# Two-layer graph attention on one core: who writes the second tile's edges into the PSUM, and what TensorE does meanwhile

**Profiler page.** How to read it: one execution, slowest core, us unless ns; L and a number is a source line. 1 busy time by engine, 2 the same in 40 slices (tenths; PEclk the granted TensorE clock), 3 DMA queues, 4 the chain that set the end, 5 groups by cost and what they waited for, 6 DMA issues and landing times.

```text
span 1671.3 us, 37801 instructions
## 1 busy us (share of the span) xinstructions
PE 1417.2 (85%) x13278; PEld 603.4 (36%) x13278; DVE 1548.8 (93%) x1583; ACT 1491.7 (89%) x1552; POOL 896.9 (54%) x663
## 2 busy tenths in 40 slices
PE   5888888888888888888888888888888886899997
PEld 3222222222222222222222222222222235899997
DVE  6899999999999999999999999999999999777775
ACT  4899999999999999999999999999999996778874
POOL 1666666666666667666666676666666742000000
PEclk8899999999999999999999999999999998899999
DMA  5111111111111211111112111111121103888774
GB/s 175 41 53 49 52 51 50 54 54 52 53 49 51 77 50 51 51 52 52 50 51 76 50 50 51 52 52 50 51 75 50 51 27 108 299 272 318 273 273 144
DMA packets 50528, 148.04 MB, mean 89 GB/s; under 512 B 6784, under 2 KB 15488, under 8 KB 50464
## 3 DMA queue, kind: packets, MB, share of 16 engines
q1 hardware_dynamic: 50464, 147.17, 27.1%
HBM read 144.13 MB, written 2.62 MB: 88 GB/s over the span
## 4 chain that ended last, share of the span: by engine, by line
PE 37%; DVE 37%; issue 22%; DVEq 2%; ACT 0%; POOL 0%; DMA 0%; SPq 0%; POOLq 0%; ACTq 0%
DVE big L1017 34%; PE ps L675 14%; PE ps L539 11%; PE ps L546 5%; PE ps L560 5%; DVEq L1015 2%; PE ps L612 1%; PE ps L510 0%; DVE big L1205 0%; DVE fifth L1237 0%; DVEq L1017 0%; DMA big<-xT 0%; DVE big L1208 0%; DVE y_sum L1211 0%; POOL fifth L442 0%
## 5 line engine op out<-in xcount | busy, mean ns | idle before, releaser
L1017 DVE SCALAR_TENSOR_TENSOR big<-ps,low_d,fifth 128x1024 f32<-128x1024 f32 x1024 | 1232.4, 1276 | 33.0 <-PE ps L546 32.5
L729 ACT ACTIVATE big<-big,w_exp 128x1024 f32<-128x1024 f32 x1024 | 1151.9, 1144 | 80.2 <-DVE big L1017 52.7
L560 PE MATMUL ps<-big,h_tile 128*32 128x256 f32 x8192 | 629.7, 391 | 3.6 <-POOL h_tile L456 3.6
L546 PE MATMUL ps<-q_rows,pick_sb 24*128 24x512 bf16 x2048 | 399.6, 387 | 164.7 <-DVE big L1017 162.5
L442 POOL TENSOR_TENSOR fifth<-fifth,adj_in 128x1024 f32<-128x1024 f32 x128 | 325.7, 2565 | 387.7 <-DVE fifth L912 352.2
L546 PEld LDWEIGHTS ps<-q_rows,pick_sb 24*128 24x128 bf16 x2048 | 96.2, 91 | 639.5 <-DVE big L1017 554.5
L560 PEld LDWEIGHTS ps<-big,h_tile 128*32 128x32 f32 x8192 | 175.6, 108 | 230.3 <-issue 190.0
L449 POOL TENSOR_TENSOR rest<-rest 128x1024 bf16<-128x1024 f32 x128 | 242.9, 1898 | 10.0
L447 POOL TENSOR_TENSOR rest<-adj_in 128x1024 f32<-128x1024 f32 x128 | 242.3, 1893 | 0.0
L675 PE MATMUL ps<-fifth,big 128*128 (+1 forms) x2048 | 230.4, 276 | 5.5 <-DVE big L1298 5.5
L675 PEld LDWEIGHTS ps<-fifth,big 128*128 128x128 f32 x2048 | 230.2, 193 | 5.6 <-DVE big L1298 5.6
(11 more groups left out here) (141 smaller groups left out, 289.3 us busy)
## 6 DMA issues: line engine op xcount, KB each, us to landing
adj_in<-adjT SPq DMA_DIRECT2D x128, 512.0 KB, 4.0
agg<-adjT SPq DMA_DIRECT2D x128, 512.0 KB, 5.2
z_wide<-z_inv_rows SPq DMA_DIRECT2D x32, 128.0 KB, 4.6
big<-xT SPq DMA_DIRECT2D x4, 512.0 KB, 5.5
adj_in<-x SPq DMA_DIRECT2D x4, 512.0 KB, 4.3
out<-big SPq DMA_DIRECT2D x8, 256.0 KB, 6.1
big<-pick SPq DMA_DIRECT2D x1, 512.0 KB, 8.0
q_rows<-big SPq DMA_DIRECT2D x24, 16.0 KB
```

The source lines that it names most:

```text
L546: last = nc.tensor.matmul(z_ps[:, q, b, :], pick_sb[b * HP:b * HP + QT, h, :], q_rows[b * HP:b * HP + QT, ib * IB + b * HALF:ib * IB + (b ...
L560: last = nc.tensor.matmul(acc[c * HP:(c + 1) * HP, g, b, half * QUART:(half + 1) * QUART], h_tile[:, q, g * HG + c, :], weights[:, q, g * ...
L729: nc.scalar.activation(weights[:, q, h, :], weights[:, q, h, :], ACT.Exp, scale=w_exp[:, h:h + 1]).then_inc(weight_ready, 1)
L1017: nc.vector.scalar_tensor_tensor(out=weights[:, q, h, :], in0=z_ps[:, q, :, :].rearrange("p b n -> p (b n)"), scalar=low_d[:, bass.ds((jt ...
```

**Timings so far.**

| | us |
|---|---|
| median of three runs | 1674.24 (1673.19 to 1674.6) |
| the profiled execution's own time | 1673.11 |
| its span | 1671.3 |
| DVE busy | 1548.8 (93%) |
| ACT busy | 1491.7 (89%) |
| PE busy | 1417.2 (85%) |
| POOL busy | 896.9 (54%) |
| one score pass (DVE L1017) | 1.276 mean, 1024 of them |
| one Exp (ACT L729) | 1.144 mean, 1024 of them |
| one Abs (ACT L704) | 1.042 mean, 130 of them |
| one no-edge pass (DVE L912) | 0.682 mean, 130 of them |
| one subtraction (POOL L442) | 2.565 mean, 128 of them |
| one bf16 parts pass (POOL L447, L449) | 1.893, 1.898 mean, 128 of each |

**Reference program.**

```python
# first layer, H = 8, D = 16, ALPHA = 0.2
h = (x @ W.T).reshape(n, H, D)
a_src = jnp.einsum('nhd,hd->nh', h, attn_src)
a_dst = jnp.einsum('nhd,hd->nh', h, attn_dst)
attn = a_src[:, None, :] + a_dst[None, :, :]
attn = attn + adj_matrix[:, :, None] * edge_W[:, 0] + edge_b
attn = jnp.where((adj_matrix > 0)[:, :, None], attn, -jnp.inf)
attn = jnp.where(attn >= 0, attn, ALPHA * attn)
attn = jax.nn.softmax(attn, axis=1)
h_out = jnp.einsum('ijh,jhd->ihd', attn, h).reshape(n, H * D)
y = relu(layernorm(h_out @ fuse_W.T + fuse_b) * ln_g + ln_b)
x = layernorm(x + y)
# second layer
logits = where(adj != 0, adj * (x @ H_v)[None, :], lowest)
x = layernorm(x + softmax_over_edges(logits) @ x)
```

**Patch.** The second tile of a pair (q = 1) gets its edges into the PSUM by one ScalarE pass from the f32 tile, times 4 (`raw_b`), issued after the pair before has made its last score and ahead of that pair's last Exp; TensorE makes them for the first tile only. In slot 1 TensorE now issues the first four late gathers of the pair before ahead of its wait for ScalarE's pass and of the head; the other four stay in slots 5 to 8. For the second tile GpSimd makes the no-edge pass (a tensor_scalar) and takes over the table for the other sign: it multiplies the edges by 5 (`fives`) and adds that to the no-edge table, which replaces one Abs of ScalarE; one pair of passes for bf16 parts goes. VectorE keeps the no-edge pass of the first tile. Some semaphores are merged.

```diff
 AGG0 = 2
 SC0 = 2
 QUART = HALF // 2
-LATE = {s: (s - 1,) for s in range(1, 9)}
+LATE = {s: (s - 1,) for s in range(5, 9)}
 EARLY = {9: (0,), 10: (1,), 11: (2,), 12: (3,), 13: (4, 5), 14: (6, 7)}
 
 
...
 
                 for r in range(AHEAD):
                     sp.wait_ge(neg_ready, kk * AHEAD + r + 1)
-                    sp.wait_ge(adj_mm, kk * AHEAD + r + 1)
+                    sp.wait_ge((adj_mm, raw_copied)[r % 2], kk * AHEAD + r + 1)
                     sp.dma_start(adj_in[:, r, :], adjT[bass.ds(kk * (AHEAD * P) + r * P, P), :]).then_inc(adj_arrived[r], 16)
 
             def z_rows_of(v, ib):
...
         def _(pool):
 
             pool.sem_inc(agg_n_ready, NG)
+            pool.sem_inc(signs_b_ready, 1)
+            nc.gpsimd.memset(five_col[:, :], 1.0 / ALPHA).then_inc(zeroed, 1)
             nc.gpsimd.memset(h_tile[:, :, :, :], 0.0).then_inc(zeroed, 1)
             nc.gpsimd.memset(src_cols[:, :], 0.0).then_inc(zeroed, 1)
             nc.gpsimd.memset(hx_tile[:, :], 0.0).then_inc(zeroed, 1)
-            pool.wait_ge(zeroed, 3)
+            pool.wait_ge(zeroed, 4)
             nc.gpsimd.memset(hx_tile[:, D:DV], 1.0).then_inc(zeroed, 1)
             nc.gpsimd.memset(ones[:, :], 1.0).then_inc(zeroed, 1)
 
-            def no_edge_minus(k, r):
-
-                pool.wait_ge(no_edge_ready, k + 1)
+            def no_edge_minus(kp, r):
+
+                pool.wait_ge(no_edge_ready, kp + 3)
                 nc.gpsimd.tensor_tensor(vals[:, r, 0:IB], vals[:, r, IB:2 * IB], adj_in[:, r, :], ALU.subtract).then_inc(neg_ready, 1)
-
-            def adj_parts(k, r, q):
-
-                pool.wait_ge(adj_mm, AHEAD - 1 + k)
-                nc.gpsimd.tensor_tensor(rest[:, q, :], adj_in[:, r, :], upper(adj_in[:, r, :]), ALU.subtract).then_inc(rest_ready, 1)
-                pool.wait_ge(rest_ready, k + 1)
-                nc.gpsimd.tensor_tensor(lower(rest[:, q, :]), rest[:, q, :], upper(rest[:, q, :]), ALU.subtract).then_inc(parts_ready, 1)
 
             def hidden(k, jt, q):
 
...
             pool.wait_ge(f_ready, 1)
             pool.wait_ge(hid_ready, NT // HT)
 
-            def prepare(kp, jj, r):
-
-                for q in range(2):
-                    no_edge_minus(kp * 2 + 2 + q, (r + 2 + q) % AHEAD)
-                adj_parts(kp * 2 + 2, (r + 2) % AHEAD, 0)
-                for q in range(2):
-                    hidden(kp * 2 + q, jj * 2 + q, q)
-                adj_parts(kp * 2 + 3, (r + 3) % AHEAD, 1)
+            def prepare(kp, m, jj, r):
+
+                nxt = (r + 2) % AHEAD
+                no_edge_minus(kp, nxt)
+                pool.wait_ge(adj_arrived[nxt + 1], (m + (r + 2) // AHEAD) * 16 + 16)
+                pool.wait_ge(score_ready, kp * SLOTS + SC0)
+                pool.wait_ge(signs_b_ready, kp + 1)
+                nc.gpsimd.tensor_tensor(fives[:, :], adj_in[:, nxt + 1, :], five_col[:, 0:1].to_broadcast([P, IB]), ALU.mult).then_inc(fives_ready, 1)
+                nc.gpsimd.tensor_scalar(vals[:, nxt + 1, IB:2 * IB], adj_in[:, nxt + 1, :], 0.0, NO_EDGE, ALU.is_le, ALU.mult).then_inc(no_edge_b_ready, 1)
+                pool.wait_ge(no_edge_b_ready, kp + 1)
+                nc.gpsimd.tensor_tensor(vals[:, nxt + 1, 0:IB], vals[:, nxt + 1, IB:2 * IB], adj_in[:, nxt + 1, :], ALU.subtract).then_inc(neg_ready, 1)
+                hidden(kp * 2, jj * 2, 0)
+                pool.wait_ge(adj_mm, AHEAD + kp * 2 + 2)
+                nc.gpsimd.tensor_tensor(rest[:, :], adj_in[:, nxt, :], upper(adj_in[:, nxt, :]), ALU.subtract).then_inc(rest_ready, 1)
+                hidden(kp * 2 + 1, jj * 2 + 1, 1)
+                pool.wait_ge(rest_ready, kp + 2)
+                nc.gpsimd.tensor_tensor(lower(rest[:, :]), rest[:, :], upper(rest[:, :]), ALU.subtract).then_inc(parts_ready, 1)
+                pool.wait_ge(fives_ready, kp + 1)
+                nc.gpsimd.tensor_tensor(vals[:, nxt + 1, IB:2 * IB], vals[:, nxt + 1, IB:2 * IB], fives[:, :], ALU.add).then_inc(signs_b_ready, 1)
+
 
             def two_pairs(ib, jj):
 
-                prepare(ib * PAIRS + jj * 2, jj * 2, 0)
-                prepare(ib * PAIRS + jj * 2 + 1, jj * 2 + 1, 2)
+                m = ib * (PAIRS // 2) + jj
+                prepare(ib * PAIRS + jj * 2, m, jj * 2, 0)
+                prepare(ib * PAIRS + jj * 2 + 1, m, jj * 2 + 1, 2)
 
             def over_z(ib):
 
...
 
             def largest_d():
 
-                pe.wait_ge(zeroed, 5)
-                pe.wait_ge(d_diag_ready, 1)
+                pe.wait_ge(zeroed, 6)
+                pe.wait_ge(d_max_ready, 2)
                 nc.tensor.matmul(ps[:, 0, 0:H], ones[:, :], top_diag[:, :], start=True, stop=True).then_inc(d_top_mm, 1)
 
-            def raw_edges(kp, m, q, r):
+            def raw_edges(kp, m, r):
 
                 pe.wait_ge(adj_arrived[r], m * 16 + 16)
-                pe.wait_ge(parts_ready, kp * 2 + q + 1)
-                for n, part in enumerate((upper(adj_in[:, r, :]), upper(rest[:, q, :]), lower(rest[:, q, :]))):
+                pe.wait_ge(parts_ready, kp + 1)
+                for n, part in enumerate((upper(adj_in[:, r, :]), upper(rest[:, :]), lower(rest[:, :]))):
                     for b in range(NH):
-                        last = nc.tensor.matmul(z_ps[:, q, b, :], id_4[:, :], part[:, b * HALF:(b + 1) * HALF], start=n == 0, stop=n == 2,
+                        last = nc.tensor.matmul(z_ps[:, 0, b, :], id_4[:, :], part[:, b * HALF:(b + 1) * HALF], start=n == 0, stop=n == 2,
                                                 skip_group_check=True)
-                last.then_inc(adj_mm, 1)
+                last.then_inc(adj_mm, 2)
 
             def next_head(ib, q, h):
 
...
                 for s in range(SLOTS):
                     h, q = s // 2, s % 2
                     pe.wait_ge(score_ready, kp * SLOTS + s + 1)
-                    if h == 0:
-                        raw_edges(kp, m, q, r + q)
+                    if s == 0:
+                        raw_edges(kp, m, r)
+                    if s == 1:
+                        if second:
+                            pe.wait_ge(agg_ready[1], ib * NH)
+                        if previous or not start:
+                            for n in range(4):
+                                gather(kp - 1, 1, n, second, start)
+                        pe.wait_ge(raw_copied, AHEAD + kp * 2 + 2)
                     next_head(ib, q, h)
                     if s == 1 and start and not previous:
                         pe.wait_ge(d_max_ready, 1)
-                        nc.tensor.matmul(ps[0:H, 1, 0:P], d_max[:, :], ident_sb[:, :], start=True, stop=True).then_inc(d_rows_mm, 1)
+                        nc.tensor.matmul(ps[0:H, 1, 0:P], d_max[:, :], ident_sb[:, :], start=True, stop=True).then_inc(d_top_mm, 1)
                     if s == 3 and start and not previous:
                         largest_d()
-                    if s == 1 and second:
-                        pe.wait_ge(agg_ready[1], ib * NH)
                     if previous or not start:
                         for n in LATE.get(s, ()):
                             gather(kp - 1, 1, n, second, start)
...
                 act.wait_ge(neg_ready, AHEAD + k + 1)
                 nc.scalar.activation(vals[:, r, IB:2 * IB], vals[:, r, 0:IB], ACT.Abs, scale=1.0 / ALPHA).then_inc(abs_ready, 1)
 
+            def raw_b(m, r):
+
+                act.wait_ge(adj_arrived[r], m * 16 + 16)
+                nc.scalar.activation(z_ps[:, 1, :, :].rearrange("p b n -> p (b n)"), adj_in[:, r, :], ACT.Identity, scale=4.0).then_inc(raw_copied, 2)
+
+            act.sem_inc(raw_copied, AHEAD)
             for i in range(NT // HT):
                 act.wait_ge(hid_mm, i + 1)
                 nc.scalar.copy(hid[:, i * HT * F:(i + 1) * HT * F].rearrange("p (b t f) -> p b t f", t=2, f=F),
...
                     act.wait_ge(later_in, LATER * 16)
                     nc.scalar.activation(id_4[:, :], ident_sb[:, :], ACT.Identity, scale=4.0).then_inc(id_ready, 1)
                     nc.scalar.copy(pick_sb[:, :, :], pick_in[0:QB]).then_inc(id_ready, 1)
-            for r in range(2):
-                both_signs(r, r)
+            both_signs(0, 0)
+            raw_b(0, 1)
+            both_signs(1, 1)
 
             def leave(ib, g):
 
...
                 for b in range(NH):
                     nc.scalar.copy(agg[:, g, bass.ds(ib * IB + b * HALF, HALF)], acc[:, g, b, :]).then_inc(agg_ready[g], 1)
 
-            def pair(ib, kp, r, previous=False, first=False):
+            def pair(ib, kp, m, r, previous=False, first=False, last=False):
                 for s in range(SLOTS):
                     h, q = s // 2, s % 2
                     act.wait_ge(score_ready, SC0 + kp * SLOTS + s + 1)
+                    if s == SLOTS - 1 and not last:
+                        raw_b(m + (r + 2) // AHEAD, (r + 3) % AHEAD)
                     nc.scalar.activation(weights[:, q, h, :], weights[:, q, h, :], ACT.Exp, scale=w_exp[:, h:h + 1]).then_inc(weight_ready, 1)
```

(96 more changed lines are left out.)

**Predicted.** VectorE was taken to pace the inside of a pair and TensorE its boundary. A second score 0.39 us later in each of 64 pairs adds 25 us to the kernel before, giving 1697 us, range 1680 to 1716.

**Outcome.** The edit cost 17.1% of the run time.

The changed kernel took 1960.82 us (median of four runs, 1958.46 to 1962.95) against 1673.72 us for the kernel before beside it: 1.1712 times as long, 95% interval 1.1698 to 1.1726. That is 287 us more, more than eleven times the 25 us that had been forecast.

A forecast was written before the change was run, and what follows sets the result against it.

The forecast's parts named there:

- the 25 us that had been forecast: Main stage, 64 pairs: the second score comes 0.39 us later in each, 25 us in all; slower had chance 0.82.
- The step that failed: Inside each pair: the fifteen score passes behind the second score keep their pace, so only its 0.39 us delay counts.
- The term that was summed: Ahead of the second head: four gathers, 1.86 us, replace raw matmuls, 1.47 us; 0.39 us later per pair, 25 us over 64.
- VectorE's removed no-edge pass gains nothing: Pair boundary: 0.64 us leaves VectorE, but the first score still waits for the first tile's raw matmuls; next to no gain.
- The opening: Start of the kernel: loses two VectorE passes, a gain of up to 2.5 us by a score pass's 1.28.
- to stay out of the way: ScalarE at the pair boundary: with one Abs of 1.04 us less, its copy into the PSUM follows before the gathers end.
- has room: GpSimd per pair: 14 us of work plus about 4, new passes priced at 2.57 each, still fits 20.8 us.
- The way to the other side: Pair boundary: four gathers run at shorter spacing, second score starts 0.49 us earlier than now, giving 1643 us; faster 0.12.

**Why the prediction was wrong: right on the way, but it took the clock for granted.**

The prediction said 1697 us, slower by 25, and the kernel took 1960.82. The direction was right, for a reason that accounts for about 25 us; the size was wrong by a factor of more than eleven, and the main cause was not in the forecast.

**The main cause of the outcome.** TensorE's clock fell to half in 63 of the 64 pairs. The change moved four gathers out of slots 1 to 4 into a burst ahead of the second head, which left slots 2 to 4 with a head alone: in 2.4 us there TensorE worked for 0.39 us. Behind it, in one pair near 720 us, the granted clock went from 1.00 to 0.50 and stayed there for 20 us of 25.7; over the main stage it averaged 0.65, where the kernel before had 1.00. At half clock a head and a gather take 1.55 us a slot, more than the 1.19 us of VectorE's pass, so VectorE, which had set the pace, waited for TensorE for 297.3 us in all, 265 more than before. Three runs isolate it. The kernel before with the four gathers moved and nothing else took 2045.87 us at a clock of 0.68, so the move alone is enough. The changed kernel with its other four late gathers moved to slots 2 to 5, so that slots 6 to 8 held a head alone, took 1867.21 us at a clock of 0.72: in 31 pairs the clock fell in those slots, but in 32 already in slot 5, with a gather in each slot behind the burst and one idle of 0.73 us. Both were launched once, and stand far outside the spread of the others. So the fall moves with the matmuls, but three slots with a head alone are not the only thing that brings it. And the whole change with extra matmuls by zeros in slots 2 to 4, and with GpSimd's weighted features made 2.4 us earlier, held 1.00 and took 1698.45 us: about 262 of the 287 us came back with the clock, 25 stayed as the change at full clock.

**The step that failed** is the sentence that the fifteen score passes behind the second one keep their pace. It priced heads and gathers by rows at full clock, and never asked whether a clock that had been 1.00 through the whole stage would stay so when its work was pushed together. It was a wrong assumption, not a wrong size: in the changed kernel the score passes of the middle slots stand 1.55 us apart and two near the pair's end 2.40, where 1.19 had been the rule.

**The term that was summed** held, nearly. It said that four gathers (1.86 us) in place of six raw matmuls (1.47 us) delay the second score by 0.39 us a pair. In the changed kernel the first two heads begin 2.19 us apart, 0.41 more than before. In the run with slots 2 to 4 filled by zeros and the features earlier, where the clock held, a pair took 21.14 us in the median against 20.86, and that run was 24.8 us slower than the kernel before. That VectorE's removed no-edge pass gains nothing fits the same figures. The opening, for which the prediction allowed a gain of up to 2.5 us, gained nothing: the first score pass starts at 29.1 us in the changed kernel and at 28.9 before.

**ScalarE** was to stay out of the way, and in the changed kernel it did: in that pair its pass into the PSUM ended at 719.17, the four gathers about a microsecond later, and in no pair does TensorE wait for this pass. With the gathers put back behind the heads it binds: TensorE then waits for that pass in 62 pairs, 55.5 us in all.

**GpSimd** has room, as the prediction said, in sum: 1129.7 us over 64 pairs is 17.7 us of a pair. But its no-edge pass took 3.63 us, not the 2.57 taken for it, and the order of its work mattered, which the prediction left out. With the gathers put back and this order kept, the gather of slot 9 waited for GpSimd's weighted features in nearly every pair (0.93 us in one of them), and the clock fell right there in 56 pairs: 1851.75 us. With the features made ahead of one subtraction, and nothing else changed, it took 1674.62 us. In the changed kernel itself this wait shows once only, and eight times with four matmuls by zeros in each of slots 2 to 4, where most pairs ran at full clock.

**The way to the other side** that the prediction named, the second score starting as early as the first one ends, is real in another form: with the gathers back in their slots and the features earlier, the 53 pairs that kept the clock took 20.29 us in the median, 0.6 us less than before. What this could have brought was lost again to the clock, which fell in ten pairs, mostly behind TensorE's wait for ScalarE's pass; that run's ratio of 1.0015 (0.9991 to 1.0040) is no gain that can be told.

**How the rows could have warned.** In the kernel before, TensorE was idle 162.5 us for VectorE at the heads and busy 85% of the stage, spread evenly: each slot had a head and, mostly, a gather. The change took 6 raw matmuls out of each pair and packed four gathers into one place, and both make some stretch thinner. The Trainium skill, page "TensorE: Matmul & The Clock Gate", section "HAM oscillation — how this bites in real kernels", describes a kernel whose matmul bursts alternate with waits and which loses the clock in every turn of its loop; the trace here agrees in kind, with a granted clock of 0.65 where it was 1.00, though the waits here are for VectorE's score passes and short. What no run here tells is how near to the edge the kernel before stands.

**What to carry to other kernels.**

Where TensorE is not the bottleneck but carries small matmuls all along, its work has a second use: it keeps the clock. Before moving matmuls into a wait, look at the slots they leave; a saving there, or a late input from a helper engine, can halve TensorE's speed, here for some twenty microseconds of a pair, and make it the bottleneck. A look at the granted clock by windows shows whether a surprising slowdown is of this kind, and matmuls that add zeros can put it to the test; four a slot were too few here to hold the clock in every pair, six, with the features earlier, held it.

**What the runs showed of the hardware.**

- The clock fell behind waits that were short: in the changed kernel's pair near 720 us the longest idle of TensorE between the burst and the fall was 1.30 us, and with the four gathers put back behind the heads a wait of 0.93 us for GpSimd went right ahead of the fall.
- Once down, it could stay down although TensorE had work without a break. From 724.4 to 743.4 the profile shows no idle of TensorE and the clock was 0.50; it was 0.99 again in the window from 743.4 on, while the next pair's raw matmuls ran. In more than half of the pairs of the changed kernel it came back earlier, in slots 13 and 14, among heads and gathers, so the raw matmuls are not what it takes.
- GpSimd's compare-and-multiply by constants (one input, 128x1024 f32) took 3.63 us, longer than its additions and subtractions of two inputs (2.37 to 2.38 us). The Trainium skill, page "GPSIMD Engine Reference", section "4.1 Engine selection", has one-input work at roughly line rate and two-input work about twice as slow as VectorE; for this pass the measurement says otherwise, and it decides. VectorE's same pass took 0.68 us.
